# Linear attention regrouped: keys times rows first, then the value weight

**Profile.** The page is one execution under the profiler, slowest core; times in us unless marked ns, Lnnn a source line. Parts: engine busy times, 40 slices in busy tenths (PEclk is TensorE's granted clock), DMA queues, the critical chain, the costliest instruction groups (busy, mean ns, idle before and its releaser), DMA issues.

```text
span 2779.9 us, 46330 instructions
## 1 busy us (share of the span) xinstructions
PE 2281.0 (82%) x14898; PEld 1765.7 (64%) x14898; DVE 1360.0 (49%) x4148; ACT 1312.3 (47%) x2615; POOL 582.7 (21%) x655
## 2 busy tenths in 40 slices
PE   4979989657687788849999999999967659578974
PEld 3979979555354455637787777777756526345654
DVE  5867767533243333435556555555644314243443
ACT  4755557423233334436666666666633314233432
POOL 2112210153433343230000000000013351432234
PEclk9989999878798899869999999999988879789986
DMA  6070000011111122110000000000001111212222
GB/s 218 0 282 5 0 0 0 11 40 45 49 46 52 49 66 59 53 28 1 0 0 0 0 0 0 0 0 0 0 6 34 44 44 52 55 50 69 71 56 68
DMA packets 123489, 108.02 MB, mean 39 GB/s; under 512 B 14524, under 2 KB 103092, under 8 KB 123008
## 3 DMA queue, kind: packets, MB, share of 16 engines
q1 hardware_dynamic: 105952, 77.05, 8.8%
q0 software_dynamic: 16384, 27.68, 4.0%
q10 hardware_dynamic: 1056, 2.10, 0.3%
HBM read 51.86 MB, written 60.82 MB: 41 GB/s over the span
## 4 chain that ended last, share of the span: by engine, by line
PE 42%; another core or an unknown queue 6%; DVE 3%; issue 2%; ACT 1%; POOL 0%; DMA 0%; POOLq 0%; DVEq 0%; ACTq 0%; SPq 0%
PE lin_bank L897 8%; PE lin_bank L905 7%; PE moe_bank L1479 4%; PE lin_bank L967 4%; PE moe_bank L1493 4%; PE lin_bank L943 4%; PE moe_bank L1483 4%; PE lin_bank L930 2%; PE lin_bank L959 2%; DVE moe_act L1645 1%; PE moe_bank L1469 1%; DVE lin_heads L1158 1%; PE moe_bank L1437 0%; DVE all_x L1663 0%
## 5 line engine op out<-in xcount | busy, mean ns | idle before, releaser
L1549 ACT ACTIVATE moe_fc<-moe_bank,all_b_fc 128x512 f32<-128x512 f32 (+3 forms) x448 | 244.7, 549 | 690.1 <-PE moe_bank L1479 340.1
L1397 POOL DMA_INDIRECT rows_in<-moe_xn,moe_put_at x256 | 250.4, 978 | 1360.4 <-DVE moe_put_at L1633 1227.5
L1479 PE MATMUL moe_bank<-moe_rowsT,all_w_fc 128*128 128x512 f32 (+3 forms) x896 | 382.0, 510 | 153.0 <-ACT moe_fc L1549 61.6
L1645 DVE SCALAR_TENSOR_TENSOR moe_act<-moe_bank,all_b_moe_gate,moe_fc 128x512 f32<-128x512 f32 (+3 forms) x448 | 256.2, 577 | 439.2 <-PE moe_bank L1483 201.3
L1483 PE MATMUL moe_bank<-moe_rowsT,all_w_gate 128*128 128x512 f32 (+3 forms) x896 | 370.7, 497 | 26.3 <-issue 14.3
L1407 POOL DMA_INDIRECT moe_landed<-rows_out,moe_take_at x256 | 257.0, 1004 | 503.9 <-issue 272.3
L1493 PE MATMUL moe_bank<-all_w_proj,moe_act 128*128 128x128 f32 x2432 | 306.9, 283 | 28.8 <-issue 27.9
L1493 PEld LDWEIGHTS moe_bank<-all_w_proj,moe_act 128*128 128x128 f32 x2432 | 295.8, 199 | 30.5 <-issue 29.2
L1479 PEld LDWEIGHTS moe_bank<-moe_rowsT,all_w_fc 128*128 128x128 f32 x896 | 163.6, 211 | 238.4 <-issue 111.1
L1483 PEld LDWEIGHTS moe_bank<-moe_rowsT,all_w_gate 128*128 128x128 f32 x896 | 173.2, 209 | 166.7 <-issue 118.2
L1654 DVE TENSOR_TENSOR moe_expert_out<-moe_bank,all_b_proj 128x512 f32<-128x512 f32 (+3 forms) x112 | 58.1, 519 | 408.5 <-remote 237.4
(11 more groups left out here) (208 smaller groups left out, 3716.6 us busy)
## 6 DMA issues: line engine op xcount, KB each, us to landing
moe_rows<-rows_in SPq DMA_DIRECT2D x48, 256.0 KB
rows_out<-moe_expert_out SPq DMA_DIRECT2D x48, 256.0 KB
rows_in<-all_zeros SPq DMA_DIRECT2D x1, 9728.0 KB, 28.0
rows_out<-all_zeros SPq DMA_DIRECT2D x1, 9728.0 KB, 53.1
rows_in<-moe_xn,moe_put_at POOLq DMA_INDIRECT x256
moe_landed<-rows_out,moe_take_at POOLq DMA_INDIRECT x256
moe_rows<-rows_in SPq DMA_DIRECT2D x16, 192.0 KB
rows_out<-moe_expert_out SPq DMA_DIRECT2D x16, 192.0 KB
```

The source lines that it names most:

```text
L1397: nc.gpsimd.indirect_dma_start(k.rows_in, bass.IndirectOffsetOnAxis(put_at[:, i, h:h + 1], 0), xn[:, b % XN, t, :], None, bounds_check=ROW ...
L1479: nc.tensor.matmul(bank[FC + j % 2][:, 0:c.width], k.w_fc[:, e, j * P:(j + 1) * P], rowsT[:, i % 2, 0:c.width], start=True, stop=True).the ...
L1549: nc.scalar.activation(fc[:, j, 0:c.width], bank[FC + j % 2][:, 0:c.width], ACT.Identity, bias=k.b_fc[:, e * MC + j:e * MC + j + 1]).then_ ...
L1645: nc.vector.scalar_tensor_tensor(act_in[:, i % 2, j, 0:c.width], bank[GATE + j % 2][:, 0:c.width], k.b_moe_gate[:, e * MC + j:e * MC + j + ...
```

**Old kernel.**

| what | value |
|---|---|
| the profiled execution / its span | 2781.68 us / 2779.9 us |
| PE busy over the span | 2281.0 us (82%) |
| DVE / ACT / POOL busy over the span | 1360.0 / 1312.3 / 582.7 us |
| granted TensorE clock, mean of the span | 0.905 |
| 1260 to 1640 us, inside the linear loop: PE busy | 379.05 of 380.00 us |
| same stretch: DVE / ACT / POOL busy | 218.29 / 245.24 / 0.00 us |
| same stretch: granted clock | 1.00 |
| eighth head product of two passes in a row starts at | 1599.76 and 1625.16 us |

**Computes.**

```python
q = _split_heads(x @ Wq); k = _split_heads(x @ Wk)
v = _split_heads(x @ Wv); g = _split_heads(x @ Wg + bg)
q = jax.nn.elu(q) + 1.0
k = jax.nn.elu(k) + 1.0
g = jax.nn.sigmoid(g)
kv = jnp.einsum('bhnd,bhne->bhde', k, v)
k_sum = k.sum(axis=-2)
z = 1.0 / jnp.clip(jnp.einsum('bhnd,bhd->bhn', q, k_sum), 1e-06)
out = jnp.einsum('bhnd,bhde->bhne', q * SCALE, kv)
out = out * z[..., None] * g
return out.transpose(0, 2, 1, 3).reshape(b, n, h * d) @ Wo
```

**Modification.** The value projection and its copies go. In their place the keys are multiplied with the normalised rows (`XK`, 256 rows contracted, 128 x 512 out, two halves), ScalarE copies the two halves to SBUF, and `keys_values` multiplies them with the value weight. The last column of the rows is overwritten by ones for the key sum; since rows sum to zero, the last row of the value weight is subtracted from all the others once. GpSimd keeps that copy of the rows. Queries and gates take bank (j+2)%4, and the orders of work of TensorE, ScalarE and VectorE change.

```diff
+                def XK(b, lag, h):
+                    if h == 0:
+                        pe.wait_ge(xn1_ready.sem, xn1_ready.at(b, lag))
+                    pe.wait_ge(k_sb.sem, k_sb.at(b, lag, 2 + h))
+                    for t in range(TILES):
+                        last = nc.tensor.matmul(bank[h][:, :], xn1[:, t, :], k_feat[:, t, h * HU:(h + 1) * HU],
+                                                start=(t == 0), stop=(t == TILES - 1))
+                    last.then_inc(xk_ps.sem, 1)
+
+                def Q(b, lag, j):
+                    if j < 2:
+                        pe.wait_ge(k_sb.sem, k_sb.at(b, lag, j + 2))
+                    else:
+                        pe.wait_ge(xk_sb.sem, xk_sb.at(b, lag, j - 2))
                     for i in range(2):
                         c = 2 * j + i
-                        last = nc.tensor.matmul(bank[j][:, i * SEQ:(i + 1) * SEQ], w[:, c * P:(c + 1) * P], xT[:, :],
+                        last = nc.tensor.matmul(bank[(j + 2) % UNITS][:, i * SEQ:(i + 1) * SEQ], k.wq[:, c * P:(c + 1) * P], xT[:, :],
                                                 start=True, stop=True)
...
                 def keys_values(b, g):
-                    if g == 0:
-                        pe.wait_ge(k_sb.sem, k_sb.at(b))
-                        pe.wait_ge(v_sb.sem, v_sb.at(b))
+                    pe.wait_ge(xk_sb.sem, xk_sb.at(b, 0, g))
                     pe.wait_ge(o_sb.sem, o_sb.at(b, -1, OUTS - 2 + g))
                     for i in range(PAIRS // HALVES):
-                        for t in range(TILES):
-                            for r in range(2):
-                                h = 2 * (g * (PAIRS // HALVES) + i) + r
-                                last = nc.tensor.matmul(bank[4 + g][r * 64:(r + 1) * 64, i * DH1:(i + 1) * DH1],
-                                                        k_feat[:, t, h * DIM_HEAD:(h + 1) * DIM_HEAD], v1[:, t, h, :],
-                                                        start=(t == 0), stop=(t == TILES - 1))
+                        for r in range(2):
+                            h = 2 * (g * (PAIRS // HALVES) + i) + r
+                            last = nc.tensor.matmul(bank[4 + g][r * 64:(r + 1) * 64, i * DH1:(i + 1) * DH1],
+                                                    xk[:, g, (h % 8) * DIM_HEAD:(h % 8 + 1) * DIM_HEAD], wv1[:, h, :],
+                                                    start=True, stop=True)
                     last.then_inc(kv_ps.sem, 1)
...
                     apply_heads(b, 2)
-                    V(b, 1, 0)
                     transpose_heads(b, 0)
                     apply_heads(b, 3)
-                    V(b, 1, 1)
+                    Q(b, 1, 0)
                     apply_heads(b, 4)
-                    V(b, 1, 2)
+                    XK(b, 1, 0)
                     transpose_heads(b, 1)
                     apply_heads(b, 5)
-                    V(b, 1, 3)
-                    Q(b, 1, 0)
+                    XK(b, 1, 1)
+                    Q(b, 1, 1)
                     apply_heads(b, 6)
                     transpose_heads(b, 2)
-                    Q(b, 1, 1)
+                    Q(b, 1, 2)
                     apply_heads(b, 7)
-                    Q(b, 1, 2)
+                    Q(b, 1, 3)
                     transpose_heads(b, 3)
-                    Q(b, 1, 3)
                     G(b, 1, 0)
+                    G(b, 1, 1)
                     project_out(b, 0)
-                    G(b, 1, 1)
+                    G(b, 1, 2)
                     project_out(b, 1)
-                    G(b, 1, 2)
                     G(b, 1, 3)
                     transpose_x(b, 2)
...
-                    for j in range(UNITS):
-                        copy_v(b, 1, j)
-                    queries(b, 1)
+                    negative(b, 1, 0, q_ps, q_neg, 2)
+                    exponential(b, 1, 0, q_neg, q_exp)
+                    copy_xk(b, 1, 0)
+                    copy_xk(b, 1, 1)
+                    for j in range(1, UNITS):
+                        negative(b, 1, j, q_ps, q_neg, (j + 2) % UNITS)
+                        exponential(b, 1, j, q_neg, q_exp)
...
+                pool.wait_ge(ready, 3)
+                pool.sem_inc(xk_ps.sem, xk_ps.credit)
+                with pool.Fori(0, BATCHES) as b:
+                    pool.wait_ge(xn_ready.sem, xn_ready.at(b))
+                    pool.nop(nofuse=True)
+                    pool.wait_ge(xk_ps.sem, xk_ps.at(b, -1))
+                    pool.nop(nofuse=True)
+                    nc.gpsimd.tensor_copy(xn1[:, :, 0:DIM - 1], xn[:, :, 0:DIM - 1]).then_inc(xn1_ready.sem, 1)
...
                     divide(b, 5)
+                    query_feature(b, 1, 0)
                     divide(b, 6)
                     gate(b, 2)
+                    query_feature(b, 1, 1)
                     divide(b, 7)
-                    query_feature(b, 1, 0)
                     gate(b, 3)
-                    query_feature(b, 1, 1)
                     query_feature(b, 1, 2)
                     query_feature(b, 1, 3)
                     update(b)
```

More of the change, by code:

```diff
@@ L843, in lin_stage @@
         qT = k.sb("qT", [P, PAIRS, SEQ])
-        v1 = k.sb("v1", [P, TILES, HEADS, DH1])
+        xn1 = k.sb("xn_ones", [P, TILES, DIM])
+        pick = k.sb("pick_last_row", [P, P])
+        wv1 = k.sb("wv_less_last_row", [P, HEADS, DH1])
+        xk = k.sb("rows_keys", [P, HALVES, HU])
         kv = k.sb("kv", [P, PAIRS, 2 * DH1])
@@ L852, in lin_stage @@
         ready = k.sem("constants_ready")
+        row_ps = k.sem("last_row_in_psum")
+        wv1_sb = k.sem("wv_less_last_row_ready")
         xn_ready = Signal(k, "xn_ready")
@@ L855, in lin_stage @@
         xT_sb = Signal(k, "xT_ready", credit=1)
-        k_ps, v_ps, q_ps, g_ps = (Signal(k, f"{n}_in_psum", per=UNITS) for n in "kvqg")
+        xn1_ready = Signal(k, "xn_ones_ready")
+        k_ps, q_ps, g_ps = (Signal(k, f"{n}_in_psum", per=UNITS) for n in "kqg")
+        xk_ps = Signal(k, "rows_keys_in_psum", per=HALVES, credit=1)
+        xk_sb = Signal(k, "rows_keys_ready", per=HALVES)
         k_neg, q_neg = (Signal(k, f"{n}_negative_part", per=UNITS) for n in "kq")
@@ L859, in lin_stage @@
         k_sb, q_sb = (Signal(k, f"{n}_ready", per=UNITS) for n in "kq")
-        v_sb = Signal(k, "v_ready", per=UNITS)
         g_sb = Signal(k, "gate_ready", per=UNITS, credit=1)
@@ L889, in transpose_x, with K @@
                     last.then_inc(xT_ps.sem, 1)
-                def project_rows(b, lag, j, w, was_read, done, bank_lag):
-                    t, h = j // 2, j % 2
+                def K(b, lag, j):
                     if j == 0:
                         pe.wait_ge(xT_sb.sem, xT_sb.at(b, lag))
-                    pe.wait_ge(was_read.sem, was_read.at(b, bank_lag, j))
-                    nc.tensor.matmul(bank[j][:, :], xT[:, t * P:(t + 1) * P], w[:, h * HU:(h + 1) * HU],
-                                     start=True, stop=True).then_inc(done.sem, 1)
@@ L900, in project_columns @@
-                def project_columns(b, lag, j, w, was_read, done):
-                    pe.wait_ge(was_read.sem, was_read.at(b, lag, j))
+                    pe.wait_ge(g_sb.sem, g_sb.at(b, lag - 1, (j + 2) % UNITS))
+                    nc.tensor.matmul(bank[j][:, :], xT[:, j // 2 * P:(j // 2 + 1) * P], k.wk[:, j % 2 * HU:(j % 2 + 1) * HU],
+                                     start=True, stop=True).then_inc(k_ps.sem, 1)
+                def XK(b, lag, h):
[6 more added lines that the diff above has]
+                    last.then_inc(xk_ps.sem, 1)
@@ L906, in project_columns @@
                                                 start=True, stop=True)
[L907 to L916, removed]
-                def G(b, lag, j):
-                    project_columns(b, lag, j, k.wg, q_sb, g_ps)
+                    last.then_inc(q_ps.sem, 1)
@@ new lines, in G, with last_row @@
+                def G(b, lag, j):
+                    pe.wait_ge(q_sb.sem, q_sb.at(b, lag, j))
+                    for i in range(2):
+                        c = 2 * j + i
+                        last = nc.tensor.matmul(bank[(j + 2) % UNITS][:, i * SEQ:(i + 1) * SEQ], k.wg[:, c * P:(c + 1) * P], xT[:, :],
+                                                start=True, stop=True)
+                    last.then_inc(g_ps.sem, 1)
+                def last_row():
+                    pe.wait_ge(ready, 3)
+                    for h in range(HALVES):
+                        last = nc.tensor.matmul(bank[4 + h][:, :], pick[:, :], k.wv[:, h * HU:(h + 1) * HU], start=True, stop=True)
+                    last.then_inc(row_ps, 1)
@@ L973, in _ @@
                 transpose_x(0, 0)
-                for part in (K, V, Q, G):
-                    for j in range(UNITS):
+                last_row()
+                for part, n in ((K, UNITS), (XK, HALVES), (Q, UNITS), (G, UNITS)):
+                    for j in range(n):
                         part(0, 0, j)
                 transpose_x(0, 1)
```

(44 more changed lines are left out.)

**After the run.** The kernel now needs 0.72% more time.

The changed kernel takes 2800.49 us (median of 10 runs, 2795.06 to 2803.27) against 2778.6 us of the kernel before on the same chip. The ratio is 1.0072, with a 95% interval from 1.0057 to 1.0088: slower by 16 to 24 us.

The account below looks back on a forecast made before the run. TensorE was taken to bound the linear loop; a pass gains 1.0 us and loses about 1.45, going from 25.40 to 25.85 us, 31 x 0.45 = 14 us more. Forecast 2792 us, range 2777 to 2808.

Parts of the forecast that it names:

- TensorE bounds the loop: Linear loop before the change: TensorE busy for 379 of 380 us at granted clock 1.00, 25.40 us a pass, 31 passes.
- The regrouping: TensorE's work per pass: XK costs what the value units did, keys times values halves from 2.02 to 1.01 us, gaining 1.0.
- The first wait: First query unit of a pass: wants the third key feature, ready after 4.94 us against 3.96 of work; waits about 1.0 us.
- the prediction's strongest rival: Loop: VectorE's chain moves up, first wait only 0.3 us, a pass gains 0.35, time 2768 us; chance of faster 0.14.
- The second wait: Last transpose of a pass: a 0.68 us query feature precedes the division it needs; wait 0.55 us, 0.35 more than before.
- The sum per pass: Loop: a pass gains 1.0 and loses about 1.45 us, to 25.85 us; 31 x 0.45 = 14 us more in all.
- Start and end of the stage: Linear stage outside the loop: changes at its start and end roughly cancel; no size given.
- A loss of granted clock: TensorE: if the stalls cost granted clock, the kernel is slower than forecast; no size or separate chance given.

**Why the prediction was right.**

The main cause of the slowdown is a wait of TensorE that came with the new order of work and the new banks: the first query unit of a pass may start only when VectorE has made the third key feature, which costs 1.14 us in each of 31 passes and more than eats the 0.94 us that the regrouping saves. With the PSUM banks given out otherwise and nothing else changed, a pass fell from 25.93 to 24.80 us and the kernel from 1.0072 to 0.9944 of the time before.

Point by point:

- TensorE bounds the loop. Right: before, it was busy for 379 of 380 us there, and every stall of it showed in full. Whatever took a stall off one pass shortened the run of 31 passes about 31 times as much: 34.8 us for 1.13 with other PSUM banks, 8.6 for 0.28 with the second query feature behind the last division, 43.3 for 1.39 with both, 25.9 for 0.84 with the third key feature ahead of the third division.
- The regrouping saves 1.0 us a pass. Nearly: rows times keys costs 0.86 us a product like the values it replaces, and keys times values fell from 2.02 to 1.08 us (1.01 was forecast), so 0.94.
- The first wait is about 1.0 us, since the third key feature ends 4.94 us after the first head product and TensorE has 3.96 us of work until then. Right: 4.95 us, a wait of 1.03, and 0.11 more in the unit that follows the wait, where 0.1 was allowed for. The trap, and the prediction's strongest rival, was to think that VectorE's chain moves up when TensorE's earlier work shrinks. The chain starts from a head product that TensorE itself makes, so it moves with TensorE, and only the work between the two counts. The diff took a value unit of 0.86 us out of just that stretch. Moving the third key feature ahead of one division cut the wait from 1.01 to 0.18 us by the step between starts, which shows that VectorE's chain was its length.
- The second wait adds 0.35 us. The mechanism was right, the size was 0.28: with the query feature put behind the last division the last transpose came 1.54 us after the eighth head product, as before the change, instead of 1.81. The forecast gave no working for its size; the feature started 0.33 us after the head product and so ran in part beside it, and only 0.28 of its 0.68 us showed.
- The sum per pass was 0.45 us, 14 us in all. Measured 0.53 and 16.8 us: the saving was 0.06 smaller, the second wait 0.07 smaller, the first with the cost behind it 0.04 larger, and 0.05 is spread over the rest. That the first two errors cancel is luck.
- Start and end of the stage roughly cancel. This step missed. The end is the same, 14.7 us from the last head product to the next stage's first product in both traces, but the start costs 3.9 us more, and 4.8 to 4.9 us more in the traces of four variants that do the same work there. The diff puts two products that pick the last row of the value weight ahead of the keys, 3.42 us at a granted clock of 0.50. Rows times keys then waits 3.73 us for all key features, where value units could follow feature by feature, and takes 4.98 us instead of 3.66 because the clock fell in that wait. Of the 8 us between the forecast 2792 and the measured 2800 us the start makes up 4 to 5 and the loop 3.
- Rivals. A loss of granted clock, named as a risk, did not come in the loop: 1.00 before and after, with stalls of about 1 us. It came at the start of the stage, behind the wait of 3.73 us. GpSimd's copy of the rows (0.40 us a pass) did not slow VectorE: the key feature's median is 681 ns in both traces. The regrouped work itself is not dearer: with other banks and the second query feature behind the last division, which take away both waits, a pass takes 24.54 us, 0.86 under the kernel before.

Two rules bear on this. TensorE's matmuls stay in program order and only weight loads are pulled ahead, says the Trainium skill in "TensorE: Matmul & The Clock Gate", section "Step-by-step: what each phase is for". The trace agrees: the fifth head product, which stands behind the waiting query unit and writes another bank, had all that it waits for when VectorE's third division ended at 1610.58, and began at 1612.21 only, after the query unit. And the Trainium skill in "PSUM — Partial Sum Buffer", section "PSUM bank collisions raise a hardware error", asks to guard PSUM with semaphores by bank and quadrant of 32 partitions, or simply by bank. A query unit fills all 128 partitions of its bank, so the wait can't just be dropped, and the choice of the bank is what decides which event is waited for. No run here left a guard out.

What stays open: how the 4 to 5 us at the start divide between the last-row products, the wait for all features and the lower clock behind it (no run changed the start alone); why the part from the last head product to the end took 719 to 729 us in the six traces; and whether the order of the second query feature, put right on top of the banks, makes the whole kernel faster, where the traces say 8 us and the timings show none.

**What to carry to other kernels.**

When a diff reorders a saturated engine, go to each new wait, take from the trace the time from the event that starts the other engine's chain to its end, and set against it the work left to the first engine between the same two points. If the chain starts from the first engine's own product, removing work elsewhere does not shorten the wait, and removing work inside the stretch lengthens it. Before giving up a rearrangement that saves work but got slower, try other banks or one swapped instruction: here other banks turned a loss of 0.7% into a gain of 0.6%, and one swapped instruction into a draw. Count the start of a stage apart: work put there once can meet a low clock and waits that the loop does not have.

**What the runs showed of the hardware that was not expected.**

- A stall costs more than the trace prints as idle time. In the changed kernel the first query unit of a pass was 1.01 us late by the steps between starts, while the row shows 0.85 us of idle time, because the modelled end of the matmul ahead (0.61 us for a step of 0.45) reaches into the gap. The unit then needs another 0.11 us itself (0.97 for 0.86). The same 0.97 shows with the third key feature ahead of the third division, where the wait was only 0.18 us (1617.48 to 1618.45), so this part was the same at these two lengths of the wait.
- The products for the last row of the value weight, ahead of the stage's loop, were paid at the low clock. Behind 25.97 us of idle time and the transposes of the first rows four recorded matmuls of 128x512 took 3.42 us at a granted clock of 0.50, where the loop needs 0.86 for two.
- The wait of 3.73 us for the key features at the start of the stage cost more than its length: the four rows-times-keys products behind it took 4.98 us in the changed kernel and 5.2 to 6.4 us in the four others, at a granted clock of 0.54 to 0.70, where the loop needs 3.44. The stalls of about 1 us in the loop left the clock at 1.00.
